# Attention block on one core: scale folded into the weights' split, first pair's parts 128 rows wide, nine exponential buffers, new places

### Which function is being tuned?

```python
h_ = (xg - mean) * rsqrt(var + 1e-6) * scale + bias      # 32 groups of 8 channels
q, k, v = conv1x1(h_, wq, bq), conv1x1(h_, wk, bk), conv1x1(h_, wv, bv)   # 4 heads of 64
attn = softmax(einsum('bhcn,bhcm->bhnm', q, k) / 16)      # 1024 x 1024 per head
x = x + conv1x1(einsum('bhnm,bhcm->bhcn', attn, v), wo, bo)

g_x = maxpool2(conv1x1(x, g_w, g_b));  phi = maxpool2(x)
attn = softmax(einsum('bnc,bck->bnk', x, phi))
W_y = conv1x1(einsum('bnk,bko->bno', attn, g_x), W_w, W_b)
out = batch_norm(W_y) + x
```

### Which lines change?

The normalisation was (x - mean) * gain + bias on x, in a pass to a scratch tensor and a second pass that rounds it. For the first batch entry, x is now only centred, in the pass that rounds it, and the gain is multiplied into the weights while they are split in parts; what the norm's bias adds goes through a small product with the weights (`beta`) into the biases of q, k and v. The second batch entry is scaled by the first one's standard deviation over its own, so that the same weights fit it. The low part of the value weights is made by VectorE and no longer by GpSimd. The high and low parts of q and k of the first pair of heads are written 128 rows wide, both heads in one instruction, and transfers spread them to the places where the products read them: six per unit for q and six for k, where there were two. There are nine exponential buffers, not eight, and the lists have new places; the warm-up products are 11, not 23. The lists of the loop and of the tail are left out here.

```diff
-EXP_BUFS = 8
+EXP_BUFS = 9
...
 PROLOGUE = [
-    ('warm', (0, 5)), ('bnvar', 0), ('whi', 'q'), ('whi', 'k'), ('warm', (1, 3)), ('stats', 0), ('stats', 1),
-    ('gmean', 0), ('gvar', 0), ('wlo', 'k'), ('gain', 0), ('norm', (0, 0)), ('norm', (0, 1)), ('warm', (2, 15)),
-    ('k', (0, 0)), ('normlo', (0, 0)), ('q', (0, 0)), ('k', (0, 1)), ('wlo', 'q'), ('normlo', (0, 1)), ('stats', 2),
-    ('stats', 3), ('whi', 'v'), ('lo', ('k', (0, 0))), ('fold', 0), ('gmean', 1), ('max', (0, 5, 0)),
-    ('max', (0, 6, 0)), ('q', (0, 1)), ('gvar', 1), ('max', (0, 3, 0)), ('max', (0, 6, 1)), ('max', (0, 0, 0)),
-    ('lo', ('q', (0, 0))), ('v', (0, 1)), ('max', (0, 3, 1)), ('max', (0, 2, 1)), ('max', (0, 1, 0)),
-    ('max', (0, 4, 1)), ('max', (0, 1, 1)), ('whi', 'og'), ('v', (0, 0)), ('max', (0, 0, 1)), ('table', 0),
-    ('max', (0, 4, 0)), ('max', (0, 5, 1)), ('max', (0, 2, 0)), ('max', (0, 7, 0)), ('max', (0, 7, 1)), ('v', (0, 2)),
-    ('shift', 0), ('v', (0, 3)),
+    ('warm', (0, 10)), ('stats', 0), ('stats', 1), ('gmean', 0), ('normlo', (0, 0)), ('bnvar', 0), ('norm', (0, 0)),
+    ('gain', 0), ('gvar', 0), ('whi', 'k'), ('whi', 'q'), ('norm', (0, 1)), ('beta', 0), ('k', (0, 0)), ('q', (0, 0)),
+    ('wlo', 'k'), ('wlo', 'q'), ('stats', 2), ('stats', 3), ('normlo', (0, 1)), ('lo', ('k', (0, 0))), ('beta', 1),
+    ('k', (0, 1)), ('gmean', 1), ('max', (0, 5, 0)), ('whi', 'v'), ('max', (0, 0, 0)), ('max', (0, 6, 1)),
+    ('lo', ('k', (0, 1))), ('wlo', 'v'), ('max', (0, 6, 0)), ('gvar', 1), ('q', (0, 1)), ('gain', 1), ('fold', 0),
+    ('lo', ('q', (0, 0))), ('v', (0, 1)), ('max', (0, 1, 0)), ('max', (0, 2, 0)), ('max', (0, 7, 0)),
+    ('max', (0, 3, 1)), ('whi', 'og'), ('max', (0, 4, 1)), ('table', 0), ('max', (0, 4, 0)), ('max', (0, 3, 0)),
+    ('warm', (2, 1)), ('max', (0, 2, 1)), ('v', (0, 0)), ('max', (0, 5, 1)), ('max', (0, 0, 1)), ('max', (0, 1, 1)),
+    ('max', (0, 7, 1)), ('v', (0, 2)), ('shift', 0),
 ]
 FILL = [
-    ('gain', 1), ('q', (1, 0)), ('k', (1, 0)), ('lo', ('q', (0, 1))),
+    ('lo', ('q', (0, 1))), ('k', (1, 0)), ('bn', 0), ('lo', ('k', (1, 0))), ('q', (1, 0)), ('v', (0, 3)),
...
+        def wide(tensor, lo, columns):
+
+            return tensor[:, 2 + lo, columns]
...
+        def moves(p):
+
+            return 96 if p == 0 else 32
...
+                    if p == 0:
+                        for h in range(2):
+                            for to in (half(h), other(h)):
+                                sp.dma_start(qhh[to, h, cols(n)].bitcast(F32),
+                                             qhh[half(h), 2, cols(n)].bitcast(F32)).then_inc(q_moved[n], 16)
+                        continue
                     for h in range(2):
                         s = slot(p, h)
                         sp.dma_start(qhh[other(h), s, cols(n)].bitcast(F32),
                                      qhh[half(h), s, cols(n)].bitcast(F32)).then_inc(q_moved[NH * p + n], 16)
...
+                elif kind == "lo" and arg[0] == "q" and arg[1][0] == 0:
+
+                    n = arg[1][1]
+                    wait_freed(sp, of[arg])
+                    for h in range(2):
+                        sp.dma_start(q2[half(h), h, cols(n)].bitcast(F32), qhh[half(h), 3, cols(n)].bitcast(F32)).then_inc(
+                            q_moved[n], 16)
+                elif kind == "lo" and arg == last_wide_k:
+
+                    for n in range(NH):
+                        wait_freed(sp, of["k", (0, n)])
+                    for h in range(2):
+                        sp.dma_start(khl[other(h), h, :].bitcast(F32), khl[half(h), 3, :].bitcast(F32)).then_inc(
+                            k_moved[0], 16)
...
                     sp.wait_ge(hi_done, max(hi_count("k", p, n) for n in range(NH)))
+                    if p == 0:
+                        for h in range(2):
+                            for tensor in (khl, k2):
+                                sp.dma_start(tensor[half(h), h, :].bitcast(F32),
+                                             khl[half(h), 2, :].bitcast(F32)).then_inc(k_moved[0], 16)
+                        continue
...
-            weights_lo("v")
             weights_lo("og")
...
-                    nc.scalar.activation(wh[:, :, W_PART[arg]], wraw[:, :, W_PART[arg]], ACT.Copy).then_inc(w_hi[arg], 1)
+                    if arg == "og":
+                        nc.scalar.activation(wh[:, :, W_PART[arg]], wraw[:, :, W_PART[arg]], ACT.Copy).then_inc(
+                            w_hi[arg], 1)
+                        return
+                    act.wait_ge(gain_ready, 1)
+                    for cc in range(CC):
+                        nc.scalar.activation(wh[:, cc, W_PART[arg]], wraw[:, cc, W_PART[arg]], ACT.Identity,
+                                             scale=gain[:, cc:cc + 1]).then_inc(w_hi[arg], 1)
...
+                    act.wait_ge(mean_ready, 1)
                     for cc in range(CC):
-                        act.wait_ge(normed[arg], cc + 1)
-                        nc.scalar.activation(hh[:, cc, cols(n)], o[:, CC * b + cc, cols(n)], ACT.Identity,
-                                             bias=vec[:, V_BIAS + cc:V_BIAS + cc + 1]).then_inc(h_hi[arg], 1)
+                        nc.scalar.activation(hh[:, cc, cols(n)], xs[:, cc, cols(n)], ACT.Identity,
+                                             bias=neg_mean[:, cc:cc + 1]).then_inc(h_hi[arg], 1)
...
-                    dst, v = (qhh, V_BQ) if kind == "q" else (khl, V_BK)
+                    dst, v = (qhh, 0) if kind == "q" else (khl, CC)
+                    act.wait_ge(bias_ready[0], 1)
                     if p >= 2:
                         act.wait_ge(scores_ready, steps_of(NH * (p - 1)))
                     c = v + p % 2
+                    if p == 0:
+                        nc.scalar.activation(wide(dst, 0, cols(n)), w, ACT.Identity,
+                                             bias=bias_qk[:, c:c + 1]).then_inc(hi_done, 2)
+                        return
+                    if p == 1:
+                        act.wait_ge(q_moved[n] if kind == "q" else k_moved[0], 96)
+                        wait_all_made(act, "max", *[(0, j, m) for j in range(2 * QT) for m in range(NH)])
                     for h in range(2):
                         nc.scalar.activation(dst[half(h), slot(p, h), cols(n)], w[half(h), :], ACT.Identity,
-                                             bias=vec[half(h), c:c + 1]).then_inc(hi_done, 1)
+                                             bias=bias_qk[half(h), c:c + 1]).then_inc(hi_done, 1)
...
+                    if not arg:
+                        nc.vector.tensor_scalar(neg_mean[:], w[:, 0:2], -1.0, None, ALU.mult).then_inc(mean_ready, 1)
...
-                    link(nc.vector.reciprocal(w[:, 6:8], w[:, 6:8]))
-                    link(nc.vector.tensor_tensor(gain[:, c], w[:, 6:8], col(V_SCALE), ALU.mult))
+                    link(nc.vector.reciprocal(w[:, 8:10], w[:, 6:8]))
                     if arg:
 
-                        link(nc.vector.tensor_tensor(w[:, 8:10], w[:, 0:2], gain[:, c], ALU.mult))
-                        link(nc.vector.tensor_tensor(offset[:, c], col(V_BIAS), w[:, 8:10], ALU.subtract))
-                    dve.sem_inc(gain_ready, 1)
+                        link(nc.vector.tensor_tensor(gain[:, c], w[:, 8:10], std0[:], ALU.mult))
+                        link(nc.vector.scalar_tensor_tensor(offset[:, c], w[:, 0:2], -1.0, gain[:, c], ALU.mult,
+                                                            ALU.mult))
+                        dve.sem_inc(gain_ready, 1)
+                    else:
+                        nc.vector.tensor_tensor(gain[:, c], w[:, 8:10], col(V_SCALE), ALU.mult).then_inc(gain_ready, 1)
+                        link(nc.vector.tensor_copy(std0[:], w[:, 6:8]))
+                    dve.sem_inc(freed["dve"], 1)
+                elif kind == "beta":
+                    if arg:
+                        nc.vector.tensor_tensor(bias_v[:], w[:, 0:CC], col(V_BV), ALU.add).then_inc(bias_ready[1], 1)
+                    else:
+                        link(nc.vector.tensor_tensor(bias_qk[:], w[:, 0:2 * CC], vec[:, V_BQ:V_BQ + 2 * CC], ALU.add))
+                        dve.sem_inc(bias_ready[0], 1)
+                    dve.wait_ge(bias_ready[arg], 1)
...
-                    dve.wait_ge(w_hi[arg], 1)
-                    nc.vector.tensor_tensor(wl[:, :, W_PART[arg]], wraw[:, :, W_PART[arg]],
-                                            wh[:, :, W_PART[arg]].bitcast(F32), ALU.subtract).then_inc(w_split[arg], 1)
-                elif kind == "norm":
-
-                    b, n = arg
-                    if b:
-                        return
-                    dve.wait_ge(gain_ready, b + 1)
-                    for i in range(b * CC, (b + 1) * CC):
-                        nc.vector.tensor_scalar(o[:, i, cols(n)], xs[:, i, cols(n)], gmean[:, i:i + 1],
-                                                gain[:, i:i + 1], ALU.subtract, ALU.mult).then_inc(normed[arg], 1)
```

(123 more changed lines are left out.)

84 lines of the change are left out of this document (36 added, 48 removed), and 11 rows, old and new, of the table TAIL.

### Where does the old version spend its time?

The page is one execution under the profiler, slowest core; times in us unless marked ns, Lnnn a source line. Parts: engine busy times, 40 slices in busy tenths (PEclk is TensorE's granted clock), DMA queues, the critical chain, the costliest instruction groups (busy, mean ns, idle before and its releaser), DMA issues.

```text
span 270.3 us, 3607 instructions
## 1 busy us (share of the span) xinstructions
PE 259.6 (96%) x1178; PEld 163.3 (60%) x1178; DVE 182.8 (68%) x307; ACT 147.5 (55%) x226; POOL 178.1 (66%) x103
## 2 busy tenths in 40 slices
PE   5898999999999999999999999999999999989995
PEld 5786676554583765563855556565647664646861
DVE  3797989978794777635669739795493160486934
ACT  2555356357873783433649266354535798723462
POOL 8201916755699979435997799999989989800000
PEclk9999999999999999999999999999999999999999
DMA  7706001301001050000004010000000000000314
GB/s 212 294 0 159 0 9 31 80 1 39 1 3 39 1 119 0 0 0 4 0 0 102 15 42 0 0 4 0 0 0 3 0 0 2 0 0 1 120 39 155
DMA packets 5201, 9.97 MB, mean 37 GB/s; under 512 B 896, under 2 KB 1088, under 8 KB 5184
## 3 DMA queue, kind: packets, MB, share of 16 engines
q1 hardware_dynamic: 5040, 9.74, 12.6%
q10 hardware_dynamic: 144, 0.01, 0.0%
HBM read 3.42 MB, written 2.10 MB: 20 GB/s over the span
## 4 chain that ended last, share of the span: by engine, by line
PE 86%; DVE 9%; DMA 2%; issue 1%; ACT 1%; SPq 0%
PE ps L1088 21%; PE ps L1072 11%; PE ps L991 10%; PE ps L1073 10%; PE ps L925 8%; PE ps L927 7%; PE ps L926 7%; DVE mx L809 5%; PE ps L1002 3%; PE ps L1049 3%; PE ps L1055 3%; PE ps L936 2%; DVE khl L802 2%; DMA xs<-x 2%; PE ps L1043 1%; DVE q L802 1%
## 5 line engine op out<-in xcount | busy, mean ns | idle before, releaser
L498 POOL TENSOR_TENSOR esum<-esum,ex 128x1024 f32<-128x1024 f32 x47 | 112.2, 2388 | 13.5 <-ACT ex L691 9.8
L809 DVE TENSOR_REDUCE mx<-ps 128x1 f32<-128x512 f32 x128 | 82.9, 682 | 38.3 <-PE ps L991 37.1
L691 ACT ACTIVATE ex<-ps 128x1024 f32<-128x1024 f32 x64 | 65.2, 1024 | 45.3 <-PE ps L1073 44.3
L1088 PE MATMUL ps<-ex,vt 128*64 128x512 f32 x256 | 60.3, 601 | 0.0
L1072 PE MATMUL ps<-qhh,khl 128*128 128x512 f32 x128 | 52.4, 410 | 0.1
L1073 PE MATMUL ps<-q,k 128*128 128x512 f32 x128 | 50.2, 393 | 0.0
L991 PE MATMUL ps<-khl,qhh 128*128 128x512 f32 (+1 forms) x128 | 46.8, 414 | 0.6 <-DVE q L802 0.3
L1088 PEld LDWEIGHTS ps<-ex,vt 128*64 128x64 f32 x256 | 16.4, 136 | 31.5 <-issue 28.7
L1072 PEld LDWEIGHTS ps<-qhh,khl 128*128 128x128 f32 x128 | 24.0, 188 | 17.7 <-issue 11.4
L991 PEld LDWEIGHTS ps<-khl,qhh 128*128 128x128 f32 (+1 forms) x128 | 22.9, 187 | 16.4 <-DVE mx L809 7.1
L824 DVE RECIPROCAL rden<-rden 128x128 f32<-128x128 f32 x32 | 29.1, 932 | 4.2 <-ACT rden L611 3.8
(11 more groups left out here) (137 smaller groups left out, 366.6 us busy)
## 6 DMA issues: line engine op xcount, KB each, us to landing
xs<-x SPq DMA_DIRECT2D x8, 256.0 KB, 5.0
qhh<-qhh SPq DMA_DIRECT2D x16, 128.0 KB, 2.3
k<-khl SPq DMA_DIRECT2D x8, 256.0 KB, 3.8
out<-xs SPq DMA_DIRECT2D x8, 256.0 KB, 2.0
wraw<-w_all SPq DMA_DIRECT2D x1, 640.0 KB, 7.5
wraw<-w_all SPq DMA_DIRECT2D x1, 512.0 KB, 5.6
q<-stage SPq DMA_DIRECT2D x16, 2.0 KB
ww<-ww_all SPq DMA_DIRECT2D x1, 128.0 KB, 7.0
```

The lines of the kernel that those rows point to most:

```text
L498: nc.gpsimd.tensor_tensor(e, a, ex[:, g % EXP_BUFS, :], ALU.add).then_inc(summed, 1)
L691: nc.scalar.activation(ex[:, g % EXP_BUFS, :], flat[:, cols(g % 2, 2 * HALF)], ACT.Exp, scale=SCALE).then_inc(exp_done, 1)
L809: nc.vector.tensor_reduce(mx[:, u % 2, j, n:n + 1], w, axis=AX.X, op=ALU.max).then_inc(freed["dve"], 1)
L1088: last = nc.tensor.matmul(ps[half(h), ACC, :], vt[:, p // 2, t, c:c + HC], ex[:, g % EXP_BUFS, cols(h)], start=(t == 0), stop=(t == TILES ...
```

### What were the times without the change?

| | |
|---|---|
| time, median of 3 runs | 272.88 us (270.83 to 273.38) |
| the profiled execution: its time, its span | 272.1 us, 270.3 us |
| TensorE busy | 259.6 us (96%) |
| VectorE busy | 182.8 us (68%) |
| GpSimd busy | 178.1 us (66%) |
| ScalarE busy | 147.5 us (55%) |
| chain of waits: TensorE, VectorE, DMA | 86%, 9%, 2% |

### What was predicted before the run?

It took TensorE to bound the middle and VectorE the prologue and first loop steps. Net 3.8 us less VectorE time, minus 0.5 us for a wait, left 3.3 us: 272.9 to 269.6 us, range 266.5 to 272.6 us.

### What happened to the run time?

The kernel now needs 1.1% less time.

| | before | after |
|---|---|---|
| time, median | 272.56 us (270.83 to 273.38, 6 runs) | 269.09 us (268.19 to 270.94, 6 runs) |
| ratio after to before | | 0.9892, 95% interval 0.9856 to 0.9928 |
| profiled execution, span | 270.3 us | 266.5 us |
| its first exponential starts | 40.6 us | 38.8 us |
| its last exponential starts | 233.5 us | 229.9 us |

The kernel became 1.1% faster, 3.5 us by the medians and 2.9 us by the ratio. The last three rows cut the two profiled spans at ScalarE's exponentials, of which each kernel has 64: 1.8 us are won ahead of the first one, 192.9 - 191.1 = 1.8 us between the first and the last, and 0.2 us behind.

The account below looks back on a forecast made before the run.

Parts of the forecast that it names:

- 3.3 us of gain: Whole kernel: 3.8 us less VectorE time, with 0.5 us taken off for a wait, shortens 272.9 us to 269.6 us.
- VectorE holds the prologue and the first steps of the loop: Prologue and first loop steps: VectorE is the limit, so an instruction leaving it before the loop moves everything behind it.
- The sum of what leaves and comes: Before the loop: 1.92 and 3.0 us leave VectorE, about 0.7 and 0.4 us come; net 3.8 us less.
- The ninth exponential buffer and the new places can hardly shorten it: Middle of the kernel: TensorE holds the order and loses no product, so extra buffer and reordered lists gain almost nothing.
- TensorE's busy share, 49.97 of 50 us: Middle of the kernel: TensorE is busy 49.97 of 50 us at full clock, taken as holding the order of work.
- 0.5 us for a wait at the loop's entry: Loop's entry: more transfers copy the first pair's parts, mostly under other work; 0.5 us is taken off the gain.
- the 3.8 us assumed: First pair's parts: transfers that copy them take 2.3 us and 3.8 us each from issue to landing.
- strongest way to the other side: Loop's entry: TensorE stands still about 3.5 us for six late transfers, re-placed loop adds 1.5 us; about 274.6 us.

### Why was the prediction right?

It said 269.6 us, from 3.3 us of gain; 269.1 us were measured, 3.5 us less than before by the medians and 2.9 us less by the ratio, inside the range of 266.5 to 272.6 us. The total was right, but not the way to it: the agreement is in good part luck, since the loop gave what the prediction had put at nothing, and the lighter VectorE work alone gave nothing of the 3.3 us.

**The main cause of the gain: the new places of the loop, on an entry that the lighter VectorE work keeps free.** The old and the new lists of loop and tail can be compared on both arithmetics. From the second exponential to the last it took 191.7 to 191.8 us with the old lists and 189.1 to 189.5 us with the new ones, whatever the arithmetic. Most of it is TensorE's: the 256 matmuls of the value products stand in 20 groups and no longer in 25, and a group costs about 0.43 us in the changes into it and out of it, which is an estimated 2.1 us. On the old arithmetic this was paid back at the loop's entry, where VectorE was busy with the low parts until 43.6 us and the second exponential came 3.8 us after the first: new lists alone gave a ratio of 0.9969. The new arithmetic, prologue and fill with the old lists of loop and tail gave 1.0002. Only both together gave 0.9892.

**VectorE holds the prologue and the first steps of the loop, so that what leaves it moves everything behind it: right at the entry, wrong for the first half of the prologue.** In the kernel before, the chain of waits between 37.7 and 47.5 us ran through ScalarE's and VectorE's evictions, low parts and maxima; afterwards it is TensorE alone. With about 4.5 us of idle VectorE work put back into the changed kernel, the ratio went from 0.9892 to 1.0036, 3.9 us, and the gain was gone. So the relief is needed. But from 9.25 to 23.7 us the chain of the kernel before ran through TensorE: 15 warm-up products until 15.28 us, then mostly products of k and q. The last operand of the first product, the low part of the input, was ready at 12.52 + 1.41 = 13.9 us, so the warm-up products stood in its way; the change leaves them out, and the prediction had no term for that.

```profile
23.23 0.47 PE ps L991 x2
23.70 1.88 DVE mx L809 x3
```

```profile
12.52 1.41 DVE L787 SCALAR_TENSOR_TENSOR hl<-o,vec,hh 128x512 fp32r<-128x512 f32 x2
```

**The sum of what leaves and comes, 3.8 us of VectorE less: much less of it lay ahead of the last maximum.** The scaling pass (1.92 us) is gone, and a low part of the first pair takes one instruction of 0.74 us and not two with 1.51 us. But the new order also moved the last low part of k ahead of the last maximum, and the split of the value weights took 0.87 us and not 0.7 us. VectorE was busy for 25.0 us and not 26.1 us until then, 1.1 us less, and the last maximum came 1.3 us earlier (32.92 and not 34.20 us). In the trace of the changed kernel with eight buffers it came at 35.6 us, later than before, after the same 25.0 us of work. The rest of the relief lies at the loop's entry.

**"The ninth exponential buffer and the new places can hardly shorten it": this step failed for the places.** The buffer gives nothing: with eight the ratio was 0.9895 and with nine 0.9892, and from the first to the last exponential it took 191.0 and 191.1 us. The places gave about 3.0 us on the new arithmetic by the ratios. What failed is the reading of TensorE's busy share, 49.97 of 50 us, as "no room". In the profile a matmul of the value products is shown 0.60 us long, though two of them start 0.20 us apart on average, so the 0.52 us from the last of a group to the next product lies under its record and counts as busy. The Trainium skill, page "Perfetto Trace Analysis", section "Tensor Engine Instruction (MATMUL, LD_WEIGHTS)", says that the end of a TensorE instruction is estimated from its size and not observed; the 0.60 us beside the 0.20 us fit that.

**0.5 us for a wait at the loop's entry: not there.** The new transfers of k took 5.3 us to land, more than the 3.8 us assumed, yet TensorE's longest wait at the entry of the changed kernel is 0.2 us. It is the order that avoids it. With the old fill and loop on the new arithmetic TensorE stood still for 3.46 us, until the transfers of q's low part had landed, and the kernel took 277.5 us. The prediction's strongest way to the other side had such a stop of about 3.5 us, for the landing and issuing after the last low part. The stop had that size, but what brought it about was another thing, that these transfers stood behind others on SyncE's queue and left 4.6 us late.

**Not in the prediction: TensorE's clock level in the prologue.** The kernel before ran its 15 middle warm-up products from 9.25 to 15.28 us, and its first real product found the high level. The changed kernel has put 16 small bias products on the path, and it ran them in 1.93 us in one execution and in 3.55 us in another with the same prologue. VectorE's addition that waits for them came 2.2 us later there, and the first exponential at 41.5 us and not 38.8 us; in the kernel before it came at 40.6 us. So by the first exponential the new prologue had gained 1.8 us in the one execution and lost 0.9 us in the other, which fits that the new arithmetic with the old loop shows no gain. The total came out near the forecast although neither the loop's places nor the clock was priced in it.

### What carries over to other kernels?

When work leaves one engine, look at what else holds the order there: the new arithmetic with the old loop gave nothing and the new places alone 0.3%, while both gave 1.1%. A new transfer on an in-order queue has to be put into the list at the moment its data is ready, since one that stands behind a transfer with a later source waits for that source: 4.6 us here. A busy share of 99% was no proof that TensorE had nothing to give: count how often it changes between kinds of products, and what a change costs from start to start.

### What did the runs show of the hardware?

A change between kinds of matmuls costs TensorE time that its busy share hides. Value products (weights of 64 columns) start 0.20 us apart on average and the others (128 columns) 0.22 us, but the first of a group starts 0.33 us after its predecessor on average, and the product behind a group 0.52 us after the last of it. The 0.52 us are the same in all changes but one of each trace, with 25 groups as with 20; there the product behind the group came 1.3 us after it.

A granted clock of 1.00 can mean that no record of the clock lies there. In the trace of the changed kernel the stretches of 1 us show half clock between 12 and 15 us (columns: start:end, length, busy time of TensorE, its weight load, VectorE, ScalarE and GpSimd, then clock, DMA share and GB/s):

```profile
11.00:12.00 1.00, 0.00 (x0) 0.00 (x0) 0.72 (x3) 1.00 (x3) 0.00 (x0) 0.80 0.91 348
12.00:13.00 1.00, 0.93 (x2) 0.83 (x3) 1.00 (x3) 1.00 (x3) 0.00 (x0) 0.50 0.14 50
...
15.00:16.00 1.00, 1.00 (x5) 0.83 (x5) 0.97 (x4) 0.69 (x1) 0.00 (x0) 1.00 0.00 0
```

TensorE did nothing between 11 and 12 us, but that is not shown to be the reason: with six more warm-up products there the clock fell as well. In TensorE's timeline the matmuls of 512 columns start 0.43 us apart until 14.8 us, and 0.23 us apart after it. These are the levels of 1.2 and 2.4 GHz (512 columns by 1.2 GHz is 0.427 us and by 2.4 GHz 0.213 us). In the trace with eight buffers they are 0.43 us apart until 18.8 us,

```profile
14.22 0.77 PE ps L990
14.99 0.43 PE ps L991
15.42 0.43 PE ps L992
```

while the stretch from 14 to 18 us has a granted clock of 1.00. The kernel with the old loop on the new arithmetic has the same pace of 0.43 us there, and its trace says 0.50:

```profile
14.00:18.00 4.00, 3.78 (x9) 3.07 (x10) 3.93 (x10) 1.01 (x2) 0.00 (x0) 1.00 0.00 0
```

```profile
14.00:18.00 4.00, 4.00 (x11) 3.15 (x10) 3.93 (x10) 0.69 (x1) 0.00 (x0) 0.50 0.00 0
```

The difference lies in what was recorded. The first clock entry in the trace with eight buffers begins at 18.8 us, with the full clock and just where the pace doubles, and a stretch ahead of all entries reads 1.00. The kernel before shows the same: its first entry begins at 14.5 us, and its warm-up matmuls start 0.21 us apart until then and 0.11 us apart from then on. So where the view says full clock at the start of a kernel, the distance between equal matmuls has to confirm it. The Trainium skill, page "TensorE: Matmul & The Clock Gate", section "Seeing it yourself", says that the trace's clock events have been seen to be unreliable on trn2. No run here shows that: the entries that are there fit the pace.

The same prologue can have its bias products at either level in different executions, 1.93 or 3.55 us.
